# An audio tower on one core: first patch tile by block pairs, the start's memsets moved, the last down product in fp32 onto turned sums

## The edit

At the start: the tile 0 blocks 2 and 3 are turned into a PSUM bank of their own and announced apart, so that ScalarE's work and the first products go by pairs of blocks; the product waits for blocks 4 to 7 only where it uses them; three memsets of GpSimd move behind the four roots of the patch tiles. In the second feed-forward: the first group of gate and up goes in two token halves behind the first two and the last two tiles, with one warming matmul instead of six. The last of the eleven down blocks leaves the scheme of transposed sums: its hidden units stay whole in fp32, its weight is multiplied by its scales by GpSimd ahead of time (`w_last`, from a small extra load), the sums of the other ten blocks are turned into four PSUM banks, and one fp32 product for each tile adds the last block there.

```diff
@@ -116,7 +116,7 @@
 def audio_tower(nc, x, w_tok, cols, rows, wqkv0, wo0, wf0, wg0, scales0, wkva, wq1, wr1, wo1,
-                words, scales1, out):
+                words, scales1, scales_last, out):
     with ExitStack() as ctx:
@@ -173,6 +173,8 @@
         woring = [sb(f"woring{s}", [P, D], F32) for s in range(2)]
+        w_last = wring[0][:, 768:1280]
+        s_last, s4_last = wring[1][:, 768:1024].bitcast(F16), wring[1][:, 1024:1536]
         wrope = sb("wrope", [P, KD, P], F32)
@@ -263,6 +265,7 @@
+        s_last_in, w_last_ready = sem("s_last_in"), sem("w_last_ready")
         last_xhat = sem("last_xhat")
@@ -272,19 +275,23 @@
+        def patch_bank(t, k):
...
+            return bank[2] if t == 0 and k in (2, 3) else bank[2 * (t % 2) + k // 4]
...
         def scale_of(j, i):
...
-            return j == NB1 - 1 or (j == NB1 - 2 and o >= 2) or (o == 3 and j % 2 == 0)
+            return (j == NB1 - 2 and o >= 1) or (o == 3 and j % 2 == 0)
...
-        LAST_ORDER = (2, 3, 0, 1)
+        LAST_ORDER = (3, 1, 0, 2)
         LATE_TERNARY = (0, 2, 4)
@@ -396,6 +403,8 @@
                 sp.dma_start(wring[s][:, 0:768], wq1[j]).then_inc(A[1][f"w_in{s}"], 16)
+                if at(j, 1):
+                    sp.dma_start(s_last, scales_last.to_broadcast([P, D])).then_inc(s_last_in, 16)
                 if s == 0:
@@ -461,13 +470,12 @@
-            root(0)
+            for t in range(TILES):
+                root(t)
...
             last.then_inc(zeroed, 1)
-            for t in range(1, TILES):
-                root(t)
             for t in range(TILES):
@@ -540,6 +548,11 @@
+            pool.wait_ge(s_last_in, 16)
+            link(nc.gpsimd.tensor_scalar(s4_last, s_last, 0.25, None, ALU.mult))
+            pool.wait_ge(w1_ready, HEADS)
+            nc.gpsimd.tensor_tensor(w_last, dn_w[:, (NB1 - 1) * D:].bitcast(F32), s4_last,
+                                    ALU.mult).then_inc(w_last_ready, 1)
             for j in range(NB1 - 1):
@@ -577,12 +590,15 @@
             for t in range(TILES):
-                act.wait_ge(tok_turned, 2 * t + 1)
+                act.wait_ge(tok_turned, 2 * t + 2 if t else 1)
                 for k in range(4):
-                    last = nc.scalar.activation(tokT[:, k, tok(t)], bank[2 * (t % 2)][:, k * TT:(k + 1) * TT],
+                    if t == 0 and k == 2:
+                        act.wait_ge(tok_turned, 2)
+                    last = nc.scalar.activation(tokT[:, k, tok(t)], patch_bank(t, k)[:, k * TT:(k + 1) * TT],
                                                 ACT.Identity, bias=cols_s[:, KI + k:KI + k + 1],
                                                 scale=cols_s[:, k:k + 1])
-                last.then_inc(tokT_low, 1)
+                    if k == 3 or (t == 0 and k == 1):
+                        last.then_inc(tokT_low, 1)
             raw(0, 0, 0)
@@ -787,11 +803,7 @@
                 else:
-                    down_back(j - 1, 0)
-                    act.wait_ge(M[1]["h_ready"], NB1)
-                    act.wait_ge(dn_done, KD * (j - 1))
-                    nc.scalar.activation(hhi[s][:], bank[3][:, 0:NT], ACT.Copy).then_inc(M[1]["hi_ready"], 1)
-                    rest = range(1, KD)
+                    rest = range(KD)
                 for o in rest:
@@ -853,7 +865,7 @@
-                dve.wait_ge(tok_turned, 2 * t + 2)
+                dve.wait_ge(tok_turned, 2 * t + 3)
                 for k in range(4, KI):
@@ -1039,8 +1051,7 @@
                         dve.wait_ge(dn_done, KD * (j - 1))
-                h = other if n == 1 and at(j, NB1 - 1) else hT[s][:]
-                nc.vector.tensor_tensor(h, other, gated, ALU.mult).then_inc(m["h_ready"], 1)
+                nc.vector.tensor_tensor(hT[s][:], other, gated, ALU.mult).then_inc(m["h_ready"], 1)
@@ -1168,8 +1179,7 @@
-                at_ = LAST_ORDER.index(o) if j == NB1 - 1 else o
-                dve.wait_ge(dn_done, KD * j + at_ + 1)
+                dve.wait_ge(dn_done, KD * j + o + 1)
                 dve.wait_ge(y_added[o], j + 1)
@@ -1184,20 +1194,12 @@
-            def last_low(s):
...
-                dve.wait_ge(M[1]["hi_ready"], NB1)
-                nc.vector.tensor_tensor(hlo[s][:], bank[3][:, 0:NT], hhi[s][:].bitcast(F32),
-                                        ALU.subtract).then_inc(M[1]["lo_ready"], 1)
...
             tile_norms(3)
...
                 mlp1(j, j % 2)
-            down_sum(NB1 - 2, 3)
-            last_low((NB1 - 1) % 2)
-            down_sum(NB1 - 2, 2)
             for o in LAST_ORDER:
-                down_sum(NB1 - 1, o)
+                if summed_by_dve(NB1 - 2, o):
+                    down_sum(NB1 - 2, o)
             r = []
@@ -1229,19 +1231,22 @@
-                    pe.wait_ge(tokT_low, t - 1)
+                    pe.wait_ge(tokT_low, t)
                     pe.wait_ge(tokT_high, t - 1)
                 for k in range(KI):
-                    b = bank[2 * (t % 2) + k // 4]
+                    b = patch_bank(t, k)
                     last = nc.tensor.transpose(b[:, (k % 4) * TT:(k % 4 + 1) * TT],
                                                xt[0:TT, t, k * P:(k + 1) * P], ident[0:TT, 0:TT])
-                    if k % 4 == 3:
+                    if k % 4 == 3 or (t == 0 and k == 1):
                         last.then_inc(tok_turned, 1)
             def embed(t, between=lambda: None):
-                pe.wait_ge(tokT_low, t + 1)
-                pe.wait_ge(tokT_high, t + 1)
+                pe.wait_ge(tokT_low, t + 2 if t else 1)
                 for k in range(KI):
+                    if t == 0 and k == 2:
+                        pe.wait_ge(tokT_low, 2)
+                    if k == KI // 2:
+                        pe.wait_ge(tokT_high, t + 1)
                     if t == 0 and k % 2 == 0:
@@ -1273,9 +1278,7 @@
                     pe.wait_ge(xlo_ready, TILES + 1)
-                    keep_warm(bank[0], 6)
...
-                    pe.wait_ge(xT_ready, (n + 1) * TILES)
+                    keep_warm(bank[0], 1)
@@ -1608,16 +1611,21 @@
                     return
-                for i, xs in enumerate((xThi, xTlo)):
-                    if i:
-                        pe.wait_ge(xlo_ready, 2 * TILES)
-                    for c in range(2):
-                        if c > i:
-                            pe.wait_ge(xlo_ready, TILES + c + 1)
-                        last = mm(bank[c][:, 0:NT], gu_w[:, 0, c * F1:c * F1 + P], xs[:, 0, :],
-                                  start=(i == 0), stop=(i == 1))
-                        if i:
-                            last.then_inc(part_done, 1)
+                for h in range(2):
+                    cols_ = slice(2 * TT * h, 2 * TT * (h + 1))
+                    for i, xs in enumerate((xThi, xTlo)):
+                        if i == 0:
+                            pe.wait_ge(xT_ready, 3 * TILES + 2 * h + 2)
+                        else:
+                            pe.wait_ge(xlo_ready, TILES + 2 * h + 2)
+                        for c in range(2):
+                            if h == 0 and c > i:
...
+                                pe.wait_ge(xlo_ready, TILES + c + 1)
+                            last = mm(bank[c][:, cols_], gu_w[:, 0, c * F1:c * F1 + P], xs[:, 0, cols_],
+                                      start=(i == 0), stop=(i == 1))
+                            if h == 1 and i == 1:
+                                last.then_inc(part_done, 1)
@@ -1653,16 +1661,17 @@
             pe.wait_ge(dve_took, 6 * NB1 - 3)
-            keep_warm(bank[0], 7)
+            keep_warm(bank[0], 9)
+            pe.wait_ge(M[1]["h_ready"], NB1)
             for o in LAST_ORDER:
-                down1(NB1 - 1, o)
-            for o in LAST_ORDER:
...
-                pe.wait_ge(y_added[o], NB1 + 1)
...
+                pe.wait_ge(y_added[o], NB1)
                 for t in range(TILES):
-                    last = nc.tensor.transpose(bank[t][0:TT, o * P:(o + 1) * P], yT[:, o, tok(t)], ident[:])
-                    if o == LAST_ORDER[-1]:
-                        last.then_inc(y_turned, 1)
+                    turn(bank[t][0:TT, o * P:(o + 1) * P], yT[:, o, tok(t)], o == LAST_ORDER[0], P)
+            pe.wait_ge(w_last_ready, 1)
+            for t in range(TILES):
+                mm(bank[t][0:TT, :], hT[(NB1 - 1) % 2][:, tok(t)], w_last, start=False,
+                   stop=True).then_inc(y_turned, 1)
@@ -1708,6 +1717,7 @@
     a["scales1"] = np.concatenate([gu, dn], axis=2).reshape(P, NB1 * NSC)
+    a["scales_last"] = np.asarray(L1_ffn_down_scales)[NB1 - 1:]
...
     arrays, args = {}, {}
```

## The computation

```python
def _L0_tok_ref(x, W, b, g1, b1, g2, b2):          # patch embedding
    x = x[:, :n_patch * TIN, :].reshape(bsz, n_patch, TIN * F)     # 448 tokens x 1024
    x = layer_norm(x, g1, b1, EPS)
    x = jnp.einsum('bpd,dh->bph', x, W) + b                        # 1024 -> 512
    return layer_norm(x, g2, b2, EPS)
...
def _L1_ffn_ref(x, gate_up_packed, gate_up_scales, down_packed, down_scales):
    w_gu = _dequant_fp4(gate_up_packed, gate_up_scales, GROUP_SIZE)   # groups of 128
    w_down = _dequant_fp4(down_packed, down_scales, GROUP_SIZE)
    gate_up = jnp.einsum('bsh,oh->bso', x, w_gu)
    gate, up = (gate_up[..., :I], gate_up[..., I:])                   # I = 1408
    h = jax.nn.silu(gate) * up
    y = jnp.einsum('bsi,hi->bsh', h, w_down)
    rms = jnp.sqrt(jnp.mean(y * y, axis=-1, keepdims=True) + EPS)
    return y / rms
...
h = _L0_tok_ref(x, ...)
h = h + _L0_attn_ref(_layernorm(h), ...)
h = h + _L0_ffn_ref(_layernorm(h), ...)
h = h + _L1_attn_ref(_layernorm(h), ...)
h = h + _L1_ffn_ref(_layernorm(h), ...)
```

## Where the time went without the edit

| what | value |
|---|---|
| three runs | 630.57, 634.97, 635.28 us; median 634.97 us |
| profiled execution | 632.36 us, span 630.6 us |
| TensorE matmul busy | 605.8 us, 96% of the span |
| VectorE busy | 472.8 us, 75% |
| ScalarE busy | 276.0 us, 44% |
| GpSimd busy | 209.2 us, 33% |
| mean granted TensorE clock | 0.994 of full speed |
| DMA | 76.00 MB, mean 121 GB/s |

### Its profile

One profiled execution on the slowest core, in us unless ns is written; L12 is line 12 of the kernel. 1 busy time (PEld: TensorE's weight loads), 2 busy tenths in 40 slices (PEclk: granted clock), 3 DMA queues, 4 the chain that ended last, 5 costly groups with the idle time before them and its releaser, 6 DMA issues. The chain is left out here.

```text
span 630.6 us, 9680 instructions
## 1 busy us (share of the span) xinstructions
PE 605.8 (96%) x3110; PEld 443.0 (70%) x3110; DVE 472.8 (75%) x857; ACT 276.0 (44%) x463; POOL 209.2 (33%) x171
## 2 busy tenths in 40 slices
PE   6999999999999999999999999999999999989994
PEld 3447767777777777768888796676766667558883
DVE  5876988777878777576655647779778778889986
ACT  1155454444544444464444232233333333476782
POOL 3110335553335553328645330000000000017994
PEclk8999999999999999999999999999999999999998
DMA  8930667555666554000410002444335434000001
GB/s 256 348 110 27 233 240 271 200 199 209 226 258 225 224 200 160 18 0 1 137 32 0 0 2 76 111 136 134 106 97 147 114 118 127 17 2 0 2 1 59
DMA packets 26121, 76.00 MB, mean 121 GB/s; under 512 B 7040, under 2 KB 7040, under 8 KB 26096
## 3 DMA queue, kind: packets, MB, share of 16 engines
q1 hardware_dynamic: 26096, 75.69, 36.3%
HBM read 74.66 MB, written 1.02 MB: 120 GB/s over the span
## 5 line engine op out<-in xcount | busy, mean ns | idle before, releaser
L460 POOL TENSOR_TENSOR rstd<-mv,half 112x1 f32<-112x1 f32 x32 | 17.6, 549 | 240.8 <-DVE mv L831 229.4
L1307 PE MATMUL acc<-zT,woring 128*128 128x448 f32 x240 | 95.6, 541 | 0.0
L1342 PE MATMUL bank<-xT,wring 128*128 128x384 f32 (+1 forms) x304 | 90.8, 441 | 0.6 <-ACT xT L607 0.6
L481 POOL TENSOR_TENSOR regB<-regB 128x1536 bf16<-128x1536 bf16 (+1 forms) x18 | 49.8, 2769 | 123.8 <-DVE regB L944 123.8
L1342 PEld LDWEIGHTS bank<-xT,wring 128*128 128x128 f32 x304 | 53.0, 190 | 34.5 <-issue 7.8
L1307 PEld LDWEIGHTS acc<-zT,woring 128*128 128x128 f32 x240 | 43.3, 190 | 33.4 <-issue 33.4
L1354 PE MATMUL bank<-wring,xT 128*128 128x128 f32 x512 | 60.5, 276 | 0.0
L895 DVE TENSOR_TENSOR smM<-bank,causal 128x448 f32<-128x448 f32 x32 | 20.0, 625 | 53.8 <-PE bank L1422 52.9
L1354 PEld LDWEIGHTS bank<-wring,xT 128*128 128x128 f32 x512 | 58.7, 192 | 0.0
L482 POOL TENSOR_TENSOR regA<-regB 128x1536 bf16 (+2 forms) x18 | 50.8, 2824 | 2.8 <-POOL regB L481 2.2
L660 ACT ACTIVATE sm<-sm 128x28 f32<-128x28 f32 x32 | 7.2, 226 | 95.5 <-DVE sm L902 95.5
(11 more groups left out here) (192 smaller groups left out, 1264.1 us busy)
## 6 DMA issues: line engine op xcount, KB each, us to landing
wring<-wqkv SPq DMA_DIRECT2D x16, 768.0 KB, 4.6
regB<-wf SPq DMA_DIRECT2D x16, 768.0 KB, 6.3
wg<-wg SPq DMA_DIRECT2D x16, 768.0 KB, 7.6
regB<-words SPq DMA_DIRECT2D x128, 66.0 KB, 2.2
woring<-wo SPq DMA_DIRECT2D x32, 256.0 KB, 2.7
wring<-wq SPq DMA_DIRECT2D x16, 384.0 KB, 3.3
krT<-scales SPq DMA_DIRECT2D x16, 192.0 KB, 3.2
regB<-scales SPq DMA_DIRECT2D x16, 192.0 KB, 3.2
```

Source lines behind the costliest of these rows:

```text
L481: link(nc.gpsimd.tensor_tensor(qr[:, cc], absw[s][:, cc], qd[:, cc], ALU.add))
L1307: last = mm(acc[o][:, 0:NT], woring[s][:, o * P:(o + 1) * P], zT[:], start=False, stop=at(j, HEADS - 2))
L1342: last = mm(packed(bq, tiles), w[:, k * P:(k + 1) * P], later((spread, dense)[n](xT[:, k, :], tiles)), start=(k == 0), stop=(k == KD - 1))
```

## Measured

About level: a run takes 0.45% less time than it did.

The changed kernel takes 629.75 us in the median of 22 runs, the kernel before 632.92 us in the median of 22 runs beside it. The ratio is 0.9955 with a 95% interval of 0.994 to 0.9971: 2.8 us less, between 1.8 and 3.8. One of the 22 runs of the changed kernel was a slow one of 1248.38 us, which the ratio leaves out. The span of the profiled execution falls from 630.6 to 628.9 us. Busy times hardly move (TensorE 605.8 to 607.0 us, VectorE 472.8 to 469.3, ScalarE 276.0 to 275.4, GpSimd 209.2 to 210.8).

A forecast was written before the change was run, and what follows sets the result against it. The prediction took TensorE (96% busy) to bound the kernel almost everywhere, with gains only where it waits: 2.8 + 0.2 + 1.0 = 4.0 us, so 634.97 - 4.0 = 631.0 us, between 627.0 and 635.0.

The forecast's parts named there:

- the start: Before the first products: third patch tile turned at about 20.3 us instead of 23.12, worth 2.8 us.
- the first group: Second feed-forward: halves hide all waits but the last products' wait for the last lower half; worth 0.2 us, no more.
- the end: Last block: four fp32 products take 3.5 us, last square starts at 623.7 us against 624.76; worth 1.0 us.
- within 1%: Whole kernel: the time changes by no more than 1% either way; chance 0.80.
- the cap by that tile's load: Start: third patch tile's load lands only at 16.37 us and is normalized at 20.20, whatever the products do.
- the products run back to back: From the third tile's turning on, TensorE's products follow without waits, so the start is worth 2.8 us.
- the low clock: Start: the first product's eight passes take 5.29 us, while twelve later ones take 5.32, so it runs at a low clock.
- VectorE has slack: Start: the moved memsets fall where VectorE has slack; no cost was counted for them.
- The slower way: First group and end: fewer warming matmuls let the clock fall; about 637 us; slower by over 1% had chance 0.03.

## Afterwards

### Why the prediction was right in its direction and too high in its size

Forecast was 4.0 us less (2.8 at the start, 0.2 at the first group, 1.0 at the end) and a time between 627.0 and 635.0 us. Measured were 629.75 us and 2.8 us less, with an interval of 1.8 to 3.8, so the direction and "within 1%" held, the size did not, and its parts were off in both directions. That the time came within 1.25 us of the 631.0 us forecast is in part luck: the forecast set out from 634.97 us, the median of three runs, where 22 runs have 632.92, and the gain that it put too high made up for part of that.

**The main cause of the gain is the second feed-forward's part, and in it the new end.** With that part put alone into the kernel before, it took 630.24 us against 632.3 (ratio 0.9962, 0.9939 to 0.9984). With the start's part alone it took 632.51 against 632.53 (0.9994, 0.9972 to 1.0016). In the traces the second feed-forward falls from 75.75 to 74.28 us, and to 74.4 with its part alone; the five traces without that part have 75.75 to 76.1 us, the three with it 74.3 to 74.8. The shortest executions fit, though each is a single one: 1.0 us less with the start's part (630.06 against 631.08), 1.6 less with the second feed-forward's (628.74 against 630.34), 2.3 less with both (628.27 against 630.57). The traces account for about 2 us; the rest of the 2.8, well inside the interval, is left open.

**The start, forecast at 2.8 us, is worth about 0.7 us at equal clock.** The forecast read the turning of the third patch tile, 23.12 us before and 20.3 to come; it came at 19.95, so the cap by that tile's load was read rightly. What failed is the step that the products run back to back from there and carry all of it to the end. Two things stood between.

First, the 23.12 us contained a stretch in which TensorE ran at 1.2 GHz: eight passes took 5.29 us where eight take 3.60 to 3.66 at 2.4 GHz. The forecast named the low clock and still counted its price as the change's gain. With TensorE in the kernel before merely kept busy through its two waits, the same products started as late as ever, yet the last token tile was normalized at 48.98 us instead of 50.42, and the whole change has it at 48.28: 1.44 us of clock and 0.70 of earlier start (1.35 and 0.79 by a second trace of that kernel). These 0.7 us are read from single traces and rest on a load of the third tile seen at 16.25 us, and the timing of the start's part alone neither shows nor excludes them. Such a stretch moves about: in the trace of the whole change it lay at 274 to 277 us, in the first feed-forward, which the change does not touch, and took 1.6 us; with the start's part alone it lay at 50 to 54 us and took 1.65. The code at 274 us is the same in both kernels, and its granted clock was 1.00 there before and 0.50 after. The Trainium skill, in "TensorE: Matmul & The Clock Gate", section "What's actually happening", says that the same kernel shows different numbers of slow matmuls from run to run. The runs here agree: over 23 runs of one session the kernel before had a mean granted clock of 0.997 in its shortest, of 630.34 us, and of 0.988 in its longest, of 635.24 us. How often it falls at each place was not settled.

Second, the forecast put the moved memsets where "VectorE has slack". It has too little there, so this cost, put at nothing, was the second step that failed. In the changed kernel VectorE ends the embedding: it takes up the last tile at 41.62 us without idle time, where before it had waited 1.18 us for TensorE. The memsets at 22.10 us stretched a VectorE operation from 0.80 to 1.86 us, and the start's lead shrank from 3.17 us at the third tile to 2.14 at the last. With the memsets moved behind the embedding's last root the operation took 0.81 us and the way from the third tile's load to the last normalized tile 31.06 us instead of 32.03; that kernel took 629.35 us, a ratio of 0.9935 (0.991 to 0.9961), whose interval overlaps that of the whole change, so that the traces and not the times show this cost. The Trainium skill, in "SBUF — State Buffer", section "Who interferes with whom", says that a VectorE operation in a two-port mode and a GpSimd operation exclude each other, the one issued first holding the ports for its whole length. The trace agrees in the order: the first memset began at 22.10 us, the VectorE operation at 22.19, and the operation took longer.

**The first group, forecast at 0.2 us, gave 0.14.** From the first normalized tile to the first scaled gate it is 6.40 us after and 6.54 before. Its last pair still waits 0.24 us for the last lower half, as forecast.

**The end, forecast at 1.0 us, gave about 1.2.** Four sums of VectorE, 2.46 us, no longer stand between the last down products and the squares, and the first square began at 621.06 us instead of 623.03. The last square gained less, 0.70 us counted from the last hidden units: the four fp32 products took 3.60 us (forecast 3.5), and they began 1.14 us behind VectorE's last sum (617.00 + 1.86 = 618.86, then 620.00), where the forecast had 0.8. The forecast stopped at that square. But the squares now come 0.86 us apart instead of 0.57, and VectorE, which takes the roots' inputs and scales the tiles in order, is no longer held up by an earlier tile when the last square is ready: it takes up the last root's input 0.72 us behind the start of that square instead of 1.19, and ends 2.29 us behind it instead of 2.75, another 0.46.

**The slower way**, a clock that falls at the end and at the first group for want of warming matmuls, did not show: in the traces the clock stayed at 1.00 through the first group and the last products.

### What to carry to other kernels

Before the time of a stretch is counted as a gain, look at its granted clock: what runs at the lower level there may run at the full level without any change, and the loss may turn up behind another wait. When a wait of the limiting engine is taken away, follow the chain on with the second engine; here VectorE took over the embedding, and GpSimd's memsets, moved to where it seemed to have slack, cost 0.97 us. At a tail of products, squares and scalings, spread the tiles to the pace of the slowest later engine, so that the last one does not queue behind the others.

### What the runs showed of the hardware that was not expected

Stretches at half clock lay in different places in executions with the same code there: at 12 to 15 us before, 50 to 54 us with the start's part alone, 274 to 277 us with the whole change, and nowhere ahead of TensorE's end in the changed kernel with its memsets behind the embedding's last root and in two traces of the kernel before with a warmed start. Two more kernels with the old order of the first products had it at the start again, at 12 to 15 and 11 to 14 us. In the first three cases TensorE had just come through waits (busy for 0.24 of the 2 us ahead of the stretch in the kernel before, for 0.65 of 2 us with the start's part alone, for 1.56 of 2 us in the whole change), and each cost 1.4 to 1.65 us. But such a wait does not decide it: the 1.86 us that TensorE waits in the first attention ahead of 50 us stand in the trace of the whole change as well (busy for 0.85 of 2 us), and there the clock stayed at 1.00.

Small GpSimd memsets of 0.5 us each are not free for VectorE: in the changed kernel they added 1.06 us to one of its operations, and ahead of the first product, in the old place, 0.5 to 1.3 us from trace to trace. And the landing of the third tile's load, issued in the same order, varied from 15.13 to 17.43 us between the traces, which is more than the start's part gains.
